# One row maximum over two PSUM banks for two query tiles, in an attention and quantized-FFN kernel

### Which function is being tuned?

```python
q = (x @ Wq).reshape(B, S, HQ, HEAD_DIM).transpose(0, 2, 1, 3)
...
scores = jnp.einsum('bhqd,bhkd->bhqk', q, k) / jnp.sqrt(HEAD_DIM)
attn = jax.nn.softmax(scores, axis=-1)
out = jnp.einsum('bhqk,bhkd->bhqd', attn, v)
...
x = _layernorm(x + out @ Wo)
x_q = jnp.clip(jnp.round(x / x_scale), QMIN, QMAX)
acc = einsum('bnd,od->bno', x_q, w_q)
x = _layernorm(x + (acc * x_scale * w_scale + bias))
```

### What was edited?

The units with an even number now lead two score matmuls, into both banks, and the units with an odd number none. The pair waits until the maxima of all tiles before it are done, and VectorE waits for both matmuls and reduces [128, 2, 512] to two columns. In the first eight units of the first batch two tiles are led in each unit, as before. The tables that place the pieces have new numbers throughout; the part for VectorE in the middle batches is shown.

```diff
 MIDDLE = dict(
-    front_dve={Q3: 5, 0: 6, 1: 11, 2: 15, 3: 17, K: 21, Q0: 28, Q1: 37, Q2: 49},
-    correct_dve=(8, 21, 39, 53),
+    front_dve={Q3: 5, 0: 6, 1: 13, 2: 15, 3: 16, K: 21, Q0: 28, Q1: 38, Q2: 51},
+    correct_dve=(8, 21, 40, 55),
     scale_dve=(8, 24, 40, 55),
-    norm_dve=(9, 28, 41, 57),
-    max_lo_dve=(13, 27, 43, 60),
-    o_lo_dve=(11, 33, 45, 62),
-    res1_dve=(15, 22, 33, 42),
-    stats1_dve=(16, 22, 34, 44),
-    maxx_dve=(19, 30, 38, 47),
-    rescale_dve=(31, 35, 49, 59),
-    res2_dve=(31, 35, 51, 60),
-    stats2_dve=(31, 36, 52, 60),
+    norm_dve=(9, 27, 41, 57),
+    max_lo_dve=(13, 26, 43, 60),
+    o_lo_dve=(11, 33, 48, 62),
+    res1_dve=(14, 22, 34, 43),
+    stats1_dve=(16, 24, 34, 45),
+    maxx_dve=(18, 28, 36, 46),
+    rescale_dve=(31, 35, 48, 58),
+    res2_dve=(31, 36, 50, 60),
+    stats2_dve=(32, 36, 53, 60),
...
@@ -296,8 +296,8 @@
             elif is_last(b) and u + LEAD >= UNITS:
                 places = ()
             else:
-                places = (u + LEAD,)
-            for place in places:
+                places = (u + LEAD, u + LEAD + 1) if u % 2 == 0 else ()
+            for place in places[:1]:
                 over, n = divmod(place, UNITS)
                 yield b + over, (p + over) % 2, n // (QT * NKV), n // QT % NKV, n % QT
 
@@ -453,9 +453,10 @@
                 if b == 0 and i == 1 and j == 0 and qt < 2:
                     pe.wait_ge(max_done, 2 * (FIRST_PAIRS - 1))
                 else:
-                    wait(pe, max_done, b * UNITS + (i * NKV + j) * QT + qt - 1)
-                nc.tensor.matmul(s_bank[:, qt % 2, :], q_stack[0:STACK, i, j, qt * P:(qt + 1) * P],
-                                 k_stack[0:STACK, p, j, :], start=True, stop=True).then_inc(s_done, 1)
+                    wait(pe, max_done, b * UNITS + (i * NKV + j) * QT + qt)
+                for tile in (qt, qt + 1):
+                    nc.tensor.matmul(s_bank[:, tile % 2, :], q_stack[0:STACK, i, j, tile * P:(tile + 1) * P],
+                                     k_stack[0:STACK, p, j, :], start=True, stop=True).then_inc(s_done, 1)
 
             def first_scores(n):
 
@@ -1026,9 +1027,9 @@
             def row_maxima(b, p, i, j, qt):
                 if j == 0 and qt == 0:
                     wait(dve, mt_done, b * GROUPS + i - 1)
-                dve.wait_ge(s_done, b * UNITS + (i * NKV + j) * QT + qt + 1)
-                nc.vector.tensor_reduce(row_max[:, i % 2, j * QT + qt:j * QT + qt + 1], s_bank[:, qt % 2, :],
-                                        AX_X, ALU.max).then_inc(max_done, 1)
+                dve.wait_ge(s_done, b * UNITS + (i * NKV + j) * QT + qt + 2)
+                nc.vector.tensor_reduce(row_max[:, i % 2, j * QT + qt:j * QT + qt + 2], s_bank[:],
+                                        AX_X, ALU.max).then_inc(max_done, 2)
 
             def first_maxima(n):
```

More of the change, by code:

```diff
@@ L45 @@
 FIRST_Q2_PE = (0, 1)
-FIRST_V_PE = (1, 3, 4)
-FIRST_AT = dict(v_act=3, vt_pe=5, vt_act=6, max_pe=0, max_act=0, max_dve=0, stack_act=3, q2_act=1, q2_dve=1)
+FIRST_V_PE = (2, 3, 4)
+FIRST_AT = dict(v_act=4, vt_pe=5, vt_act=6, max_pe=1, max_act=0, max_dve=1, stack_act=5, q2_act=1, q2_dve=2)
 FIRST_T_AHEAD = 8
@@ L53 @@
 WARM = (5, 3, 2, 0, 0, 0, 0)
-PV_AT = (15, 15, 21, 23, 28, 28, 39, 39, 47, 50, 54, 55, 62, 62, 72, 72)
+PV_AT = (15, 15, 22, 24, 28, 28, 38, 40, 48, 51, 55, 55, 62, 63, 71, 72)
 MIDDLE = dict(
-    front_pe={Q3: (0, 1, 2, 4), 0: (6,), 1: (11,), 2: (14,), 3: (16,), K: (19, 20), Q0: (23, 24, 26, 27), V: (32, 33), VT: (34,), Q1: (35, 36), Q2: (44, 46)},
-    front_act={Q3: 4, 0: 6, 1: 10, 2: 13, 3: 15, K: 21, Q0: 27, V: 32, VT: 32, Q1: 37, Q2: 47},
-    front_dve={Q3: 5, 0: 6, 1: 11, 2: 15, 3: 17, K: 21, Q0: 28, Q1: 37, Q2: 49},
-    sums_pe=(6, 19, 37, 53),
-    inv_act=(7, 19, 38, 53),
-    correct_dve=(8, 21, 39, 53),
-    scale_dve=(8, 24, 40, 55),
-    norm_dve=(9, 28, 41, 57),
-    max_pe=(11, 26, 43, 60),
-    max_hi_act=(11, 26, 42, 59),
-    max_lo_dve=(13, 27, 43, 60),
-    o_hi_act=(10, 31, 45, 61),
-    o_lo_dve=(11, 33, 45, 62),
-    wo_pe=((9, 11, 13), (16, 17, 18, 22), (33, 34), (38, 41, 42)),
-    load_sp=(6, 14, 28, 34),
-    res1_dve=(15, 22, 33, 42),
-    stats1_dve=(16, 22, 34, 44),
-    rstd1_pool=(21, 26, 37, 47),
-    norm1_act=(17, 25, 37, 46),
-    maxx_dve=(19, 30, 38, 47),
[L78 to L83, removed]
-    rescale_dve=(31, 35, 49, 59),
-    res2_dve=(31, 35, 51, 60),
-    stats2_dve=(31, 36, 52, 60),
-    rstd2_pool=(37, 42, 56, 63),
-    norm2_act=(34, 46, 55, 63))
@@ L89 @@
-FIRST = dict(
[L90 to L103, removed]
@@ L104 @@
-LAST = dict(
[L105 to L135, removed]
+    front_pe={Q3: (0, 1, 2, 3), 0: (6,), 1: (11,), 2: (14,), 3: (16,), K: (19, 21), Q0: (23, 25, 26, 27), V: (30, 32), VT: (34,), Q1: (35, 37), Q2: (45, 46)},
@@ new lines @@
+    front_act={Q3: 4, 0: 6, 1: 11, 2: 14, 3: 16, K: 21, Q0: 27, V: 31, VT: 33, Q1: 37, Q2: 48},
+    front_dve={Q3: 5, 0: 6, 1: 13, 2: 15, 3: 16, K: 21, Q0: 28, Q1: 38, Q2: 51},
+    sums_pe=(5, 20, 37, 53),
+    inv_act=(7, 20, 37, 53),
+    correct_dve=(8, 21, 40, 55),
+    scale_dve=(8, 24, 40, 55),
+    norm_dve=(9, 27, 41, 57),
+    max_pe=(12, 27, 43, 56),
+    max_hi_act=(12, 26, 41, 57),
+    max_lo_dve=(13, 26, 43, 60),
+    o_hi_act=(9, 27, 45, 61),
+    o_lo_dve=(11, 33, 48, 62),
+    wo_pe=((9, 10, 13), (16, 18, 21, 22), (33, 34), (38, 42, 43)),
@@ new lines @@
+    load_sp=(2, 15, 30, 34),
+    res1_dve=(14, 22, 34, 43),
+    stats1_dve=(16, 24, 34, 45),
+    rstd1_pool=(24, 28, 36, 48),
+    norm1_act=(19, 26, 35, 46),
+    maxx_dve=(18, 28, 36, 46),
+    round_act=(21, 29, 37, 47),
+    unround_act=(24, 30, 39, 51),
+    turn_sp=(24, 31, 44, 47),
+    bias_pool=(30, 32, 49, 52),
+    load_x_sp=(1, 2, 7, 12),
+    ffn_pe=(31, 35, 49, 58),
+    rescale_dve=(31, 35, 48, 58),
+    res2_dve=(31, 36, 50, 60),
+    stats2_dve=(32, 36, 53, 60),
+    rstd2_pool=(36, 41, 56, 63),
@@ new lines @@
+    norm2_act=(33, 45, 53, 62))
+FIRST = dict(
+    front_pe={Q3: (6, 7), 0: (11,), 1: (11,), 2: (12,), 3: (12,), K: (16, 17, 18, 19), Q0: (25, 26), V: (30, 31), VT: (35,), Q1: (43, 44, 46), Q2: (50, 53)},
+    front_act={Q3: 8, 0: 9, 1: 9, 2: 11, 3: 12, K: 20, Q0: 27, V: 31, VT: 39, Q1: 46, Q2: 53},
+    front_dve={Q3: 9, 0: 11, 1: 11, 2: 13, 3: 13, K: 20, Q0: 28, Q1: 46, Q2: 53},
+    sums_pe=(19, 21, 37, 51),
+    inv_act=(7, 21, 37, 52),
+    correct_dve=(7, 23, 40, 55),
+    scale_dve=(11, 25, 40, 55),
+    norm_dve=(14, 28, 43, 57),
+    max_pe=(12, 26, 43, 56),
+    max_hi_act=(13, 24, 41, 59),
+    max_lo_dve=(13, 26, 45, 61),
+    o_hi_act=(15, 31, 48, 59),
+    o_lo_dve=(8, 30, 49, 62),
+    load_x_sp=(1, 2, 4, 8))
@@ new lines @@
+LAST = dict(
+    front_pe={Q3: (1, 3, 6, 11)},
+    front_act={Q3: 13},
+    front_dve={Q3: 14},
+    sums_pe=(5, 15, 34, 53),
+    inv_act=(6, 17, 38, 53),
+    correct_dve=(6, 19, 38, 50),
+    scale_dve=(9, 24, 38, 58),
+    norm_dve=(9, 28, 41, 58),
+    max_pe=(11, 26, 42, 45),
+    max_hi_act=(10, 26, 42, 55),
+    max_lo_dve=(11, 26, 41, 52),
+    o_hi_act=(10, 32, 45, 59),
+    o_lo_dve=(10, 32, 44, 62),
+    wo_pe=((2, 4, 8, 12), (18, 21), (31, 32, 33, 36), (45, 47)),
+    load_sp=(4, 16, 26, 37),
+    res1_dve=(12, 23, 36, 47),
+    stats1_dve=(14, 26, 36, 48),
+    rstd1_pool=(23, 28, 45, 46),
+    norm1_act=(18, 30, 44, 48),
+    maxx_dve=(19, 32, 47, 49),
+    round_act=(21, 34, 46, 50),
+    unround_act=(22, 34, 46, 54),
+    turn_sp=(22, 30, 42, 50),
+    bias_pool=(27, 36, 50, 59),
+    load_x_sp=(29, 39, 51, 59),
+    ffn_pe=(27, 39, 50, 59),
+    rescale_dve=(28, 40, 52, 58),
+    res2_dve=(29, 40, 53, 61),
+    stats2_dve=(34, 40, 54, 62),
+    rstd2_pool=(38, 46, 57, 63),
+    norm2_act=(37, 45, 57, 63))
@@ L138, in plan_of @@
 def plan_of(front, tail):
     return MIDDLE if front and tail else FIRST if front else LAST
[L144 to L153, removed]
+WO_HI_ACT = (2, 3, 6, 7)
+WEIGHT_DVE = (10, 11, 25, 38)
+WEIGHT_ROUND_ACT = (10, 19, 30, 40)
@@ L154 @@
+WEIGHT_T_PE = (12, 20, 32, 43)
+WEIGHT_CLIP_DVE = (16, 24, 35, 43)
+WEIGHT_INT_ACT = (18, 25, 37, 47)
+WEIGHT_LOAD_SP = (1, 8, 16, 31)
+SPREAD = dict(diagonal=43, spread=56, copy=56)
+LAST_WO_PE = ((47, 73, 75), (49, 76, 61), (56, 75, 77), (66, 79, 74))
 LAST_SUMS_PE = 63
-LAST_STEPS = dict(res1=2, rstd1=0, norm1=0, maxx=7, round=4, bias=20, xqt=7, xq=6, ffn=9, rescale=12, res2=14, rstd2=30, norm2=32)
+LAST_STEPS = dict(res1=2, rstd1=5, norm1=0, maxx=8, round=3, bias=28, xqt=7, xq=5, ffn=8, rescale=14, res2=15, rstd2=33, norm2=43)
@@ L159 @@
 LAST_TILE = 2
-LAST_PV = {12: 57, 13: 59, 14: 59}
+LAST_PV = {12: 58, 13: 59, 14: 61}
 def last_tail():
```

### What did one profiled run look like?

How to read it: one execution, slowest core, us unless ns; L and a number is a source line. 1 busy time by engine, 2 the same in 40 slices (tenths; PEclk the granted TensorE clock), 3 DMA queues, 4 the chain that set the end, 5 groups by cost and what they waited for, 6 DMA issues and landing times.

```text
span 763.4 us, 12353 instructions
## 1 busy us (share of the span) xinstructions
PE 730.5 (96%) x3725; PEld 429.9 (56%) x3725; DVE 601.8 (79%) x1075; ACT 480.7 (63%) x881; POOL 585.3 (77%) x686
## 2 busy tenths in 40 slices
PE   8989999999999999999999999999999999999984
PEld 7655646665456655666366654666456663645341
DVE  4878868779887798778987798878987789878356
ACT  4356766657666676656776576666766567658634
POOL 6479868579987799687995799877986869865725
PEclk9999999999999999999999999999999999999995
DMA  7452133133323333143241333233331432121201
GB/s 225 123 164 68 36 81 111 49 92 87 110 71 84 91 86 104 56 104 85 77 126 48 93 87 109 72 86 92 80 107 54 105 85 76 33 61 53 81 27 56
DMA packets 56577, 65.58 MB, mean 86 GB/s; under 512 B 25664, under 2 KB 27712, under 8 KB 56512
## 3 DMA queue, kind: packets, MB, share of 16 engines
q1 hardware_dynamic: 55664, 62.68, 29.7%
q0 software_dynamic: 784, 2.10, 1.1%
q10 hardware_dynamic: 64, 0.02, 0.0%
HBM read 20.71 MB, written 8.39 MB: 38 GB/s over the span
## 4 chain that ended last, share of the span: by engine, by line
PE 52%; SPq 11%; POOL 11%; DVE 8%; issue 8%; ACT 5%; DMA 2%; POOLq 2%; DVEq 0%; ACTq 0%
SPq L367 10%; PE s_bank L457 9%; PE oz_bank L513 9%; POOL prob_sum L1238 8%; PE st_bank L494 8%; PE tail_bank L400 8%; PE front_bank L400 7%; DVE row_max L1030 4%; PE oz_bank L548 4%; ACT probs L825 2%; DMA xq_sb<-round_sb 2%; PE front_bank L407 2%; PE tail_bank L637 1%; POOLq L1254 1%; POOL x_tok L1266 1%
## 5 line engine op out<-in xcount | busy, mean ns | idle before, releaser
L825 ACT ACTIVATE probs<-st_bank 128x512 f32<-128x512 f32 x512 | 293.1, 595 | 157.8 <-PE st_bank L494 155.4
L1030 DVE TENSOR_REDUCE row_max<-s_bank 128x1 f32<-128x512 f32 x496 | 327.4, 681 | 65.2 <-PE s_bank L457 63.8
L1238 POOL TENSOR_TENSOR prob_sum<-prob_sum,probs 128x512 f32<-128x512 f32 x236 | 296.3, 1284 | 0.0
L457 PE MATMUL s_bank<-k_stack,q_stack 96*128 96x512 f32 x496 | 216.4, 438 | 8.3 <-DVE row_max L1030 7.2
L1238 POOL TENSOR_TENSOR prob_sum<-probs 128x512 f32<-128x512 f32 x128 | 161.4, 1284 | 76.5 <-PE oz_bank L548 39.1
L494 PE MATMUL st_bank<-q_stack,k_stack 98*128 98x512 f32 x512 | 205.2, 403 | 1.7 <-ACT probs L825 1.1
L457 PEld LDWEIGHTS s_bank<-k_stack,q_stack 96*128 96x128 f32 x496 | 93.2, 188 | 120.7 <-issue 51.8
L513 PE MATMUL oz_bank<-probs,v_tok 128*32 128x512 f32 x1024 | 128.4, 601 | 0.9 <-DVE neg_max L1049 0.6
L494 PEld LDWEIGHTS st_bank<-q_stack,k_stack 98*128 98x128 f32 x512 | 96.9, 190 | 24.7 <-ACT probs L825 9.0
L513 PEld LDWEIGHTS oz_bank<-probs,v_tok 128*32 128x32 f32 x1024 | 24.3, 108 | 57.0 <-issue 51.4
L1250 POOL TENSOR_TENSOR rs<-mv,small 128x1 f32<-128x1 f32 x64 | 12.1, 189 | 47.6 <-DVE mv L1087 47.4
(11 more groups left out here) (190 smaller groups left out, 998.7 us busy)
## 6 DMA issues: line engine op xcount, KB each, us to landing
q_stack<-q_parts SPq DMA_DIRECT2D x348, 64.0 KB, 2.0
x_tok<-in_L_attn_x SPq DMA_DIRECT2D x36, 256.0 KB, 3.0
y_sb<-in_L_attn_x SPq DMA_DIRECT2D x28, 256.0 KB, 2.7
out<-z_sb SPq DMA_DIRECT2D x28, 256.0 KB, 2.0
k_stack<-k_parts SPq DMA_DIRECT2D x84, 64.0 KB, 2.0
q_stack<-o_lo SPq DMA_DIRECT2D x24, 64.0 KB, 2.0
probs<-in_L_attn_Wq SPq DMA_DIRECT2D x1, 1024.0 KB, 7.1
prob_sum<-in_L_attn_Wo POOLq DMA_DIRECT2D x4, 256.0 KB, 4.5
```

Source lines behind the costliest of these rows:

```text
L457: nc.tensor.matmul(s_bank[:, qt % 2, :], q_stack[0:STACK, i, j, qt * P:(qt + 1) * P], k_stack[0:STACK, p, j, :], start=True, stop=True).th ...
L825: nc.scalar.activation(probs[:, kt, j, :], st_bank[:, j % 2, :], ACT.Exp, scale=SCALE).then_inc(exp_done, 1)
L1030: nc.vector.tensor_reduce(row_max[:, i % 2, j * QT + qt:j * QT + qt + 1], s_bank[:, qt % 2, :], AX_X, ALU.max).then_inc(max_done, 1)
L1238: nc.gpsimd.tensor_tensor(prob_sum[:, j, :], first, probs[:, kt, j, :], ALU.add).then_inc(sum_done, 1)
```

### How fast was the old version?

| what | before |
|---|---|
| time, median of 3 runs (lowest to highest) | 766.16 us (765.07 to 769.26) |
| the profiled execution: time, span | 765.29 us, 763.4 us |
| busy over the span: TensorE, VectorE, ScalarE, GpSimd | 730.5, 601.8, 480.7, 585.3 us |
| busy in 345 to 445 us: TensorE, VectorE, ScalarE, GpSimd | 98.29, 83.56, 64.55, 80.50 us |
| granted TensorE clock in 345 to 445 us | 1.00 |
| the same in the last 29 us (735 to 764 us): TensorE, VectorE busy; clock | 15.36, 16.87 us; 0.64 |

### Did it help?

The edit cost 3.5% of the run time.

| what | before | after |
|---|---|---|
| time, median of 3 runs (lowest to highest) | 766.16 us (765.07 to 769.26) | 793.7 us (790.52 to 797.62) |
| ratio, 95% interval | | 1.0351 (1.0325 to 1.0378) |
| the profiled execution: time, span | 765.29 us, 763.4 us | 797.62 us, 795.3 us |
| busy: TensorE, VectorE, ScalarE, GpSimd | 730.5, 601.8, 480.7, 585.3 us | 744.9, 593.1, 485.2, 587.2 us |
| busy in 345 to 445 us: TensorE, VectorE | 98.29, 83.56 us | 96.81, 80.50 us |

The change made the kernel 3.5% slower. The two profiled executions differ by 32 us, and all of it has gone by before the last softmax scores (758.39 - 726.61 = 31.8 us); the end after them is as long as it was.

A forecast was written before the change was run, and what follows sets the result against it. The prediction took TensorE to bound the middle of the run, with only its waiting to be won. From 766.2 us it took 10 us off and added 1 us for the first eight units: 757 us, range 738 to 773 us.

The forecast's parts named there:

- Two maxima of 681 ns become one of 1216 ns, 36 us less for VectorE: VectorE's maxima: joining saves 146 ns a pair, 248 times, bringing its busy time from 83.6% to about 78% in the middle.
- About 30 us of TensorE's time are waits for maxima and can be won: TensorE's score matmuls for the maxima: 360 x 42 ns plus 5.7 us idle, 20.8 us in 500 us, about 30 us overall.
- The slack in which a maximum may be late falls from 1.7 to 0.9 us, and a third of the gain comes back: Middle of the run, units of about 1.39 us: some windows still overrun, so about 10 of the 30 us is won.
- 1 us is lost in the first eight units: Start of the run: pairs now alternate strictly in the first eight units, which costs 1 us.
- The end of the run hardly moves: End of the run: bound by latency, so its time hardly changes.
- The way to the other side: Both banks held until one long maximum ends: late VectorE pieces stop TensorE, waits grow by a third, 776 us; slower given 0.26.

### Why was the prediction wrong?

**The cause.** The main cause of the 27 us is the pairing of the score tiles in the code. With every table as it was, the paired code with its one maximum took 807.8 us, where the kernel before took 767.0: 41 us more. The new tables take 14 us of that back (793.7 us); without the pairing they took 822.6 us, so they are fitted to it. With the old tables, 31.6 of the 41 us come from the joint hold: one maximum that starts when both tiles are there and gives both banks back together. With the matmuls still in pairs, but a maximum for each tile and each bank released by itself, the kernel took 776.2 us, so the pair of matmuls at every second unit is left with about 9 us. In the change itself the new tables leave little of that hold: there, separate maxima give back only 6.8 us (786.9 us), and halving the columns of the joint one 8.0 us (785.7 us). How the 27 us divide therefore depends on the order in which the pieces are added: 9 for the paired matmuls, 11 for the new tables and 7 for the joint maximum, or 9 for the matmuls, 32 for the joint maximum and 14 back by the tables.

A part of this went by way of TensorE's granted clock. It was 1.00 until 742 us in the kernel before; in the change it averaged 0.72 from 118 to 124 and from 142 to 148 us, after TensorE had stood idle there, which is 3.4 us of full speed as an estimate. With the pairing alone the same estimate gives 8.5 us.

**Two maxima of 681 ns become one of 1216 ns, 36 us less for VectorE: the length right, the sum mis-sized.** The joint maximum took 1223 ns, but VectorE's busy time fell by 8.7 us. 681 ns is the recorded length of one maximum, and a VectorE instruction that follows another directly starts before the recorded end of the first: in the kernel with the pairing alone a joint maximum that starts at 400.42 us and takes 1.23 us is followed by the next instruction at 401.56, 0.09 us before its end, and two separate maxima in a row took 1.28 us together. Joining two saves 0.06 us where they stand together. The Trainium skill's "VectorE: DVE Perf Modes", in its section on the TRN2 errata, gives a VectorE operation from PSUM 120 cycles plus its columns at 0.96 GHz; by it an estimate is 658 ns for 512 and 1192 ns for 1024 columns. The trace's 681 and 1223 ns agree within 4%.

**About 30 us of TensorE's time are waits for maxima and can be won: the step on which the whole gain stood, and wrong.** Three quarters of it was a difference in length that is no wait: 439 ns for a score matmul of the maxima against 397 ns for one of the softmax, 360 times in 500 us (15.1 of 20.8 us). With the kernel before and maxima over half their columns, VectorE was busy 118 us less, and the idle time before these matmuls fell from 5.7 to 0.5 us in that stretch; but they still took 438 ns, and the kernel gained 3.2 us. The 42 ns go with what stands before the matmul on TensorE: behind the matmuls of the values a score is recorded with 0.50 us, behind a projection with 0.40 us. The weight load's 51.3 us of waits for maxima, which were read as naming the cause, are waits of a load that runs ahead of the matmuls; the matmul itself waited 7.2 us over the whole run. A wait's total in the profile is no measure of what its removal brings.

**The slack in which a maximum may be late falls from 1.7 to 0.9 us, and a third of the gain comes back: the step that missed the slowdown.** By the 439 ns used for the other term, two matmuls and 1.22 us leave 0.68 of the 2.78 us of two units, not 0.9. Above all, it took a mean unit of 1.39 us, and units are not alike. Where TensorE has little besides scores, two units hold about 1.2 us of its work, and the pair's loop is longer than that: with the pairing alone, 0.84 us from the start of the pair to the start of the maximum, 1.23 us of maximum and 0.14 us back to TensorE, 2.21 us in all, with TensorE idle for 1.00 us of it. There was no slack there to lose: it was a loop that sets the pace. With separate maxima the same stretch ran at 1.63 and 1.76 us a pair, since one bank is filled while the other is read. Two banks that are always taken and given back together are one buffer.

**The new tables and the paired matmuls have no term in the prediction.** They were put at nothing without a reason. The paired matmuls cost about 9 us with the old tables, and with paired matmuls and separate maxima the new tables took 11 us more than the old ones.

**1 us is lost in the first eight units: too small.** The eighth softmax score started at 38.23 us before and at 42.26 us in the change, 4 us later. Half of it is the joint hold, though two tiles were led at each of these units before as well: with the old tables that score started at 38.26 us with separate maxima and at 40.32 us with the joint one. The other half comes with the new tables: 40.23 us with separate maxima and these tables.

**The end of the run hardly moves: right.** The last softmax scores start 31.8 us later than before, and the span is 31.9 us longer.

**The way to the other side**, that both banks are held until one long maximum ends, was named, and put at 776 us. The runs show that hold, but its size was taken from the waits that were there, grown by a third; it had to be taken from the loop. With the tables of the change it is only about 7 of the 27 us.

**What stays open.** Which of the moved pieces cost the 11 us is not settled, nor whether other tables would let the paired code do better. ScalarE waits for GpSimd's deviations more with the new tables (44.0 us before the two normalizations, against 14.4), but with 30 us of it taken away the change still took 794.4 us. Nor was it tried apart how the paired matmuls cost their 9 us; in the kernel with paired matmuls, separate maxima and the old tables the softmax score's weight load waited 22.6 us for exponentials, against 9.0 us before, which fits a burst that delays the softmax scores and does not prove it.

### What carries over to other kernels?

Before two buffers are filled and read as one, add up the loop from the start of the fill to the next start of it (fill, read, hand-over) and compare it with the lightest stretch of the producer's work between two fills, not with the mean one: where the loop is longer, it sets the pace, however idle the reader is. Price the removal of a wait by a run that shortens what it waits for, and a difference in length by what stands before each matmul: here some 30 us were put down to waits for maxima, and shorter maxima brought 3.2 us. Tables of placement belong to the code they were fitted to: here either half of the change alone was worse than both.

### What did the runs show of the hardware?

Two reductions of 512 columns that follow each other on VectorE took 1.28 us together, against 1.22 to 1.23 us for one of 1024 columns over two banks, though one alone shows 0.68 us. And TensorE's granted clock did not stay at full speed everywhere: with the pairing and the old tables, windows of the profile (busy time of PE, PEld, DVE, ACT, POOL, then the clock) give

```profile
45.00:145.00 100.00, 88.96 (x439) 50.63 (x438) 65.25 (x82) 59.00 (x112) 69.07 (x56) 0.93 0.25 65
145.00:245.00 100.00, 96.60 (x492) 56.30 (x491) 78.61 (x109) 62.41 (x116) 80.77 (x91) 1.00 0.31 84
```

a mean of 0.93 between 45 and 145 us, where TensorE was busy 88.96 us and part of the stretch ran at the lower of its two levels, 1.2 instead of 2.4 GHz; the kernel before had 1.00 there with 96.56 us busy, and until 742 us. The change shows two such places:

```profile
118.00:124.00 6.00, 5.07 (x22) 1.36 (x22) 2.96 (x4) 2.25 (x4) 5.90 (x6) 0.72 0.51 146
142.00:148.00 6.00, 4.62 (x23) 1.84 (x24) 2.18 (x3) 1.51 (x3) 4.22 (x4) 0.72 0.14 51
```

From 120 to 122 us its clock was 0.50. Shortly before, TensorE had stood 0.50 and 0.93 us for maxima (until 116.92 and 119.01 us), and at the second place 1.60 us for a load of `x` (until 143.38 us). In the pairing with the old tables the mean clock was 0.86 from 50 to 62, 0.57 from 118 to 130 and 0.72 from 496 to 502 us; with separate maxima and the old tables only 0.72 from 292 to 298 us. As an estimate from these means, the clock took 3.4 us of full speed from the change, 8.5 us from the pairing with the old tables and 1.7 us from its split, so that up to 7 of the 31.6 us between the last two can be the clock's. What that alone cost was not measured apart.
